# Quad 1's query and key stacks: loaded at the end of block 2 by two queues, into rooms of the down weights

### What does this kernel compute?

```python
def _L1_attn_ref(hidden_states, qkv_w, qkv_b, out_w, out_b):
    b, s, e = hidden_states.shape
    qkv = hidden_states @ qkv_w + qkv_b
    q, k, v = jnp.split(qkv, 3, axis=-1)
    ...
    q = _rope(q, cos, sin)
    k = _rope(k, cos, sin)
    scale = 1.0 / jnp.sqrt(jnp.asarray(D, dtype=hidden_states.dtype))
    scores = jnp.einsum('bqhd,bkhd->bhqk', q, k) * scale
    causal = jnp.tril(jnp.ones((s, s), dtype=scores.dtype))
    scores = scores + (1.0 - causal) * MASK_VAL
    probs = jax.nn.softmax(scores, axis=-1)
    ctx = jnp.einsum('bhqk,bkhd->bqhd', probs, v).reshape(b, s, e)
    return ctx @ out_w + out_b

x = x + _layernorm(_L0_attn_ref(_layernorm(x), ...))
x = x + _layernorm(_L0_ffn_ref(_layernorm(x), ...))
x = x + _layernorm(_L1_attn_ref(_layernorm(x), ...))
x = x + _layernorm(_L1_ffn_ref(_layernorm(x), ...))
```

### Which lines change?

Quad 1's stacks are loaded inside the second block, as the last thing that SyncE (keys) and ScalarE (queries) do there, after both have seen that quad 1's last columns are stored (b_q1). Before, SyncE issued all 12 loads as the first thing in the third block. The rooms for them are halves of the low and high down weights, which now outlive the block; quad 2's stacks get the other halves, quad 3's a room of their own. Other orders and counts are kept.

```diff
--- before.py
+++ after.py
@@ -200,10 +200,14 @@
 
 
 
+        down_h, down_l = (sb(f"down_{a}", [P, N_UP, E], F32R) for a in "hl")
+        q_rooms, k_rooms = ([a[:, k:k + N_UP // 2, :].rearrange("p k n -> p (k n)") for k in (N_UP // 2, 0)]
+                            for a in (down_h, down_l))
+        quad1_q, quad1_k = (a[0].bitcast(BF16).rearrange("p (h s) -> p h s", s=S) for a in (q_rooms, k_rooms))
+        c_ld = [sem(f"c_ld{u}") for u in range(4)]
         b_stack = whole.enter_context(ExitStack())
         mixed_st = sb("mixed_st", [P, TILES, 6], stack=b_stack)
         up_h, up_l = (sb(f"up_{a}", [P, KC, INT], F32R, stack=b_stack) for a in "hl")
-        down_h, down_l = (sb(f"down_{a}", [P, N_UP, E], F32R, stack=b_stack) for a in "hl")
         fc1_h, fc1_l = (sb(f"fc1_{a}", [P, KC, LAT], F32R, stack=b_stack) for a in "hl")
         lat_h, lat_l = (sb(f"lat_{a}", [P, N_LAT, E], F32R, stack=b_stack) for a in "hl")
         gate = sb("gate", [P, KC, NE], stack=b_stack)
@@ -837,6 +841,8 @@
                     sp.wait_ge(b_q0, 2 * 16)
                     load_stacks(sp, 0, None, quad0_k, slice(S - 2 * P, S), q0_half[2])
                     store_last(sp, 1)
+                    sp.wait_ge(b_q1, 2 * 16)
+                    load_stacks(sp, 1, None, quad1_k, slice(0, S), c_ld[1])
 
                 @block.vector
                 def _(dve):
@@ -1277,6 +1283,10 @@
                     act.wait_ge(b_q0, 2 * 16)
                     load_stacks(act, 0, quad0_q, None, LAST_COLS, q0_half[2])
                     store_last(act, 0)
+                    act.wait_ge(b_qo, (TILES // 2 - 1) * STORES * 16)
+                    act.wait_ge(b_dn, TILES)
+                    act.wait_ge(b_q1, 2 * 16)
+                    load_stacks(act, 1, quad1_q, None, slice(0, S), c_ld[1])
 
                 @block.tensor
                 def _(pe):
@@ -1562,8 +1572,10 @@
             return line["piece", n, p] + 1
 
         with ExitStack() as sc_:
-            qs = [quad0_q] + [sb(f"qs{u}", [P, QH, S], BF16, stack=sc_) for u in range(1, 4)]
-            ks = [quad0_k] + [sb(f"ks{u}", [P, QH, S], BF16, stack=sc_) for u in range(1, 4)]
+            q_rooms.append(sb("qs3", [P, QH * S // 2], F32R, stack=sc_)[:, :])
+            k_rooms.append(sb("ks3", [P, QH * S // 2], F32R, stack=sc_)[:, :])
+            qs, ks = ([first] + [a.bitcast(BF16).rearrange("p (h s) -> p h s", s=S) for a in rooms]
+                      for first, rooms in ((quad0_q, q_rooms), (quad0_k, k_rooms)))
             pt = sb("c_pt", [P, PT_RING, 512], stack=sc_)
             vs = sb("vs", [P, 4, TILES, QH * VW], stack=sc_)
             junk = sb("c_junk", [P, SLOTS, 512], BF16, stack=sc_)
@@ -1574,7 +1586,6 @@
             rec = sb("c_rec", [P, 3, TILES // 2 * QH], stack=sc_)
             raw = sb("c_raw", [P, 2, TILES // 2, QH, HD + 1], stack=sc_)
 
-            c_ld = [sem(f"c_ld{u}") for u in range(4)]
             c_one = sem("c_one")
             c_mp = sem("c_mp")
             c_mrow = sem("c_mrow")
@@ -1612,8 +1623,6 @@
                             sp.dma_start(qs[u][KR + j:KR + j + 1, :, :].rearrange("o h s -> o (h s)"),
                                          mp[:, j, :]).then_inc(c_mrow, 16)
 
-                    sp.wait_ge(b_q1, 2 * 16)
-                    load_stacks(sp, 1, qs[1], ks[1], slice(0, S), c_ld[1])
                     sp.wait_ge(b_vo, TILES * 16)
                     load_values(0, 0)
                     sp.wait_ge(b_ql, STORES * 16)
```

### Where does the old version spend its time?

The page is one execution under the profiler, slowest core; times in us unless marked ns, Lnnn a source line. Parts: engine busy times, 40 slices in busy tenths (PEclk is TensorE's granted clock), DMA queues, the critical chain, the costliest instruction groups (busy, mean ns, idle before and its releaser), DMA issues. The chain is left out here.

```text
span 635.8 us, 10261 instructions; the slowest of 8 cores (626.2 to 635.8 us)
## 1 busy us (share of the span) xinstructions
PE 582.8 (92%) x3378; PEld 350.8 (55%) x3378; DVE 474.5 (75%) x1193; ACT 281.8 (44%) x632; POOL 246.5 (39%) x381
## 2 busy tenths in 40 slices
PE   7988879999999988999755899999999999998996
PEld 3566547999999977888511343333434333324433
DVE  4679967756564697887787798999999899306884
ACT  1243332313131522223200486877878687893222
POOL 0689636215151505965604233342523325243000
PEclk8999978999999999999855699999999999998999
DMA  7622105500000020155639896472826402000000
GB/s 214 205 66 66 34 0 68 158 1 2 0 1 1 2 66 34 66 166 171 194 76 165 146 167 93 73 100 37 134 40 96 151 12 61 3 1 1 1 1 33
DMA packets 46027, 46.19 MB, mean 73 GB/s; under 512 B 7699, under 2 KB 32917, under 8 KB 45974
## 3 DMA queue, kind: packets, MB, share of 16 engines
q1 hardware_dynamic: 43328, 44.32, 31.7%
q10 hardware_dynamic: 2646, 1.21, 0.9%
HBM read 34.31 MB, written 11.01 MB: 71 GB/s over the span
## 5 line engine op out<-in xcount | busy, mean ns | idle before, releaser
L1711 ACT ACTIVATE c_pt<-psum 128x512 f32<-128x512 f32 (+3 forms) x384 | 158.2, 502 | 40.9 <-PE psum L1856 40.5
L186 DVE CUSTOM_DVE_ANT_0 c_junk<-psum,mixed 128x512 bf16<-128x512 f32 (+2 forms) x232 | 106.7, 490 | 9.9 <-PE psum L177 7.9
L1666 POOL TENSOR_SCALAR_AFFINE_SELECT c_pt<-c_pt 128x128 f32<-128x128 f32 x256 | 70.9, 292 | 84.1 <-ACT c_pt L1711 81.1
L189 DVE TENSOR_REDUCE row_mx<-psum 128x1 f32<-128x512 f32 x128 | 87.5, 684 | 15.8 <-PE psum L177 15.5
L177 PE MATMUL psum<-ks,qs 96*128 96x512 bf16 (+3 forms) x288 | 83.0, 339 | 5.9 <-DMA qs<-q_scr 5.7
L1856 PE MATMUL psum<-qs,ks 99*128 99x512 bf16 (+3 forms) x288 | 79.2, 328 | 2.8 <-DMA qs<-c_mp 2.6
L1878 PE MATMUL psum<-c_pt,vs 128*32 128x512 f32 (+3 forms) x768 | 78.7, 496 | 2.0 <-ACT c_pt L1711 2.0
L1856 PEld LDWEIGHTS psum<-qs,ks 99*128 99x128 bf16 x288 | 25.3, 97 | 50.2 <-ACT c_pt L1711 34.0
L1112 POOL TENSOR_TENSOR b_room<-b_room 128x256 f32<-128x256 f32 x32 | 22.0, 695 | 74.6 <-ACT b_room L1185 70.8
L177 PEld LDWEIGHTS psum<-ks,qs 96*128 96x128 bf16 x288 | 28.5, 99 | 36.9 <-DVE row_mx L186 13.5
L533 POOL TENSOR_TENSOR a_prod<-a_qkv 128x2048 f32<-128x2048 f32 x8 | 39.2, 4899 | 20.0 <-DVE a_qkv L389 20.0
(11 more groups left out here) (275 smaller groups left out, 1235.9 us busy)
## 6 DMA issues: line engine op xcount, KB each, us to landing
ks<-k_scr SPq DMA_DIRECT2D x36, 128.0 KB, 5.4
qs<-q_scr SPq DMA_DIRECT2D x36, 128.0 KB, 7.9
v_scr<-b_v SPq DMA_DIRECT2D x8, 512.0 KB, 3.7
vs<-v_scr SPq DMA_DIRECT2D x8, 512.0 KB, 9.7
stage<-in_w SPq DMA_DIRECT2D x6, 512.0 KB, 9.8
stage<-in_up SPq DMA_DIRECT2D x4, 512.0 KB, 11.2
stage<-in_down SPq DMA_DIRECT2D x4, 512.0 KB, 3.9
q_scr<-b_room SPq DMA_DIRECT2D x6, 256.0 KB, 3.0
```

The costliest lines, as they stand in the source:

```text
L186: return nc.vector.tensor_tensor_reduce(out=junk[:, 0:w], in0=psum_part[:, 0:w], in1=causal[:, 512 - w:512], scale=1.0, scalar=-3.4e38, op ...
L189: return nc.vector.tensor_reduce(most, psum_part[:, 0:w], X_AXIS, ALU.max)
L1666: nc.gpsimd.affine_select(out=blk, in_=blk, compare_op=ALU.is_ge, fill=0.0, base=0, pattern=[[1, P]], channel_multiplier=-1).then_inc(c_af, 1)
L1711: nc.scalar.activation(pt[:, p % PT_RING, 0:w], psum[:, line_bank[k], 0:w], ACT.Exp, scale=SCALE3).then_inc(c_ex, 1)
```

### What were the times without the change?

| | us |
|---|---|
| median of 3 executions | 634.82 |
| lowest, highest | 633.56, 650.62 |
| the profiled execution's own time | 637.74 |
| span of its slowest core (the others 626.2 to 634.3) | 635.8 |
| PE busy | 582.8 (92%) |
| DVE busy | 474.5 (75%) |
| ACT busy | 281.8 (44%) |
| POOL busy | 246.5 (39%) |

### What was expected?

Program order and DMA landings at the seam between second block and attention were taken to bound the kernel; a 5.4 us later barrier against 5.71 us of stack waiting put quad 0's step 0.3 us later: 635.2 us, range 632 to 639.5.

### What happened to the run time?

Slower: a run takes 1.1% more time than it did.

The changed kernel took 650.74 us (median of four executions, 648.76 to 654.89), and 641.26 and 640.6 us in two more; against the kernel before (634.82 and 633.56 us) these two give a ratio of 1.0106, 95% interval [1.0058, 1.0155]. Beside the kernel before on another chip the same code gave 1.0147 [1.0045, 1.025]; the undisturbed cores of that chip averaged 634.2 us for the changed kernel (34 spans) and 629.9 us before (58 spans), 4.2 us apart before rounding. The change costs about 1% (641.5 us by the first ratio), where 635.2 us was forecast.

The account below looks back on a forecast made before the run.

Parts of the forecast that it names:

- a barrier over all engines: Between second block and attention: SyncE and ScalarE reach it at 340.7 instead of before 334.87; all engines leave near 341.1.
- The small DMAs that carry quad 0's row maxima (its peaks): At the seam: issued until 355.1, they land in 1.8 us against 6.3 before, so at 357.
- quad 0's step begins 0.3 us later: End of the sum at the seam: the step begins at about 357.6, against 357.28 before.
- the barrier's 5.4 us: Behind the block's end: quad 0's last units, which started at 335.75, start about 5.4 us later.
- 5.71 us of waiting for quad 1's stacks: TensorE stands 5.71 us until 352.19 for quad 1's stacks; this wait is moved ahead of the barrier, not removed.
- The stacks have landed near 352: Quad 1's loads from two queues land near 352, so its 12 units run from about 351.9 to 357.3.
- The term of 2.7 us for six issues: Ahead of the barrier: SyncE and ScalarE each issue six loads in 2.7 us, from 338.0 to 340.7.
- a way to 640 us: Strongest slower path: stacks, sharing DMA engines with stores and values, land well after 352; the 5.4 us stay in full.
- 1 us from a sooner rise of TensorE's clock: Across the seam the clock stands at half; unbroken work from 341 on may give 1 us back.

### Why was the prediction wrong?

**What held.** The prediction said that the second block and the attention are parted by a barrier over all engines, that SyncE and ScalarE would reach it some 6 us later because they now wait for quad 1's stores and issue six DMAs each ahead of it, and that TensorE's last score units of quad 0, the first thing behind the barrier, would start later by nearly as much, 5.4 us. So it came: GpSimd, whose first instruction of the third block waits for no data, started it 23.0 us after quad 0's first scores before the change and 28.9 and 29.4 us after them in two traces of the changed kernel (averages of eight cores). The last units started 24.4 us after the first scores before, 29.1 and 29.6 us after them in the changed kernel, and TensorE's idle time ahead of them was now ended by the block's end. The small DMAs that carry quad 0's row maxima (its peaks) did land sooner, as forecast: their median from issue to landing fell from 3.6 to 2.4 us on the average core.

**Where it failed: "quad 0's step begins 0.3 us later".** Quad 0's step is the point where TensorE computes its scores again with the maxima taken off. It began 43.8 us after the first scores before, and 46.0 and 46.1 us after them in the changed kernel: 2.2 and 2.3 us later on the average core. Counted from the first issue of quad 1's loads, as all figures below, it is 3.2 and 2.7 us. Three terms of the sum were wrong.

1. The wait to be won was read on one core. The forecast set the barrier's 5.4 us against 5.71 us of waiting for quad 1's stacks, taken from the slowest core of the trace. On the eight cores of that trace this wait is 1.4 to 5.7 us, 3.6 us on average. The last units started 5.7 and 5.6 us later in the changed kernel; what can be paid back is each core's own wait, so some 2 us had to stay. With one queue instead of two, and the barrier held by the same wait for the stores and six issues, the step came 1.9 us later than before: that is the barrier's part. With one more wait ahead of the barrier and the loads as before, the barrier was left 3.1 us later, the last units started 1.9 us later and the step 0.6 us later.

2. "The stacks have landed near 352", that is, no later than with one queue. They landed later: the last one 15.6 and 14.8 us after the first issue in the changed kernel, 12.5 us before. With rooms and barrier alike, queries and keys on one queue left TensorE waiting 2.5 to 5.4 us, on two queues 4.9 to 7.4 us; the last stack landed 12.9 us and 15.3 us after the first issue. The DMA engines, busy in either case, moved 172 GB/s on one queue and 144 GB/s on two, on the average of eight cores. So the changed kernel still waits 1.1 and 0.6 us for stacks that it issues ahead of the barrier. The Trainium skill, "DMA: Bandwidth & Descriptors", section "Issuing engines are not separate DMA queues", has it that DMAs of all issuing engines run on the same 16 DMA engines and interleave; the trace agrees that no bandwidth is won (144 against 172 GB/s), and shows some lost. The term of 2.7 us for six issues was too small as well where both queues issue at once: it held on ten of the sixteen cores of the changed kernel's two traces and was 2.9 to 5.5 us on the six others, so that the barrier was left 3.7 and 3.6 us after the first issue on average, with one queue 3.1 us.

3. The sum ended at quad 0's step. The loads of quads 2 and 3 start when quad 0's peaks have landed, and quad 1's peaks queue behind them on SyncE. Before, this left TensorE 0.5 us of waiting for quad 1's peaks on average, in the two traces of the changed kernel 1.2 and 2.1 us (4.2 us on one core), and from quad 1's to quad 2's maxima it took 29.0 and 30.9 us instead of 28.2 us. With quad 1's peaks issued ahead of quad 3's loads it took 27.7 to 27.9 us on all cores. The slack is seen in the start times: quad 0's step began 1.4 us after the first of quad 2's loads was issued in the kernel before, 0.7 and 0.3 us after it in the changed one. The loads moved by 3.9 and 3.8 us, more than the computation that has to cover them. Over eight of the nine traces, all with the peaks behind the loads, the two go together: with 1.1 to 1.7 us of slack it took 28.1 to 28.4 us, with 0.7 us 29.0, with 0.4 us 29.8, with 0.3 us 30.9, and where the loads came 0.3 us behind the step's start, 31.1 us.

The prediction also named a way to 640 us: stacks that land well after 352 us, with the barrier's 5.4 us kept in full. The executions of 640.6 and 641.26 us are not that path come true. Its first half happened, its second did not (2 to 3 us of the 5.4 reached the step), and the loss at quad 1's peaks, which the prediction did not have, made up the rest.

**The clock gave nothing back.** The prediction hoped for 1 us from a sooner rise of TensorE's clock. On an undisturbed core of the changed kernel the granted clock was still 0.50 (1.2 GHz) from 355 to 360 us and 0.96 from 362 to 364 us, on the slowest core before 0.50 from 357 to 360 us and 1.00 (2.4 GHz) from 362 to 364 us; from the step's start to quad 1's maxima it took 23.8 us before and 23.8 and 23.9 us after.

**The main cause**, then, is the block's barrier, left about 6 us later because of loads that were to come early, against an average wait of 3.6 us that they could save. With the loads of both queues moved back behind the barrier, undisturbed cores (granted clock 0.935 or above) took 3.5 us less than in the changed kernel on the same chip (630.7 against 634.2 us) and 0.8 us more than before the change. With the barrier held and one queue they took 2.2 us more than before on their chip. The second queue, with which the same loads land 2.4 us later, costs about 1 us more at the step. At the step the two cover each other: with the barrier released and both queues kept it came 20.4 us after the first issue, against 20.8 and 20.3 us in the changed kernel; with the barrier held and one queue at 19.5 us, before the change at 17.6 us. Behind them come 0.8 to 2.7 us at quad 1's peaks, which follow from the step and the loads having moved: with the peaks ahead of quad 3's loads undisturbed cores took 2.7 us less than in the changed kernel with only the load of quad 0's values held back, on the same chip (631.8 against 634.4 us). The sum of 4.0 and 5.6 us to quad 3's maxima stands against 4.2 us between the undisturbed cores' spans (629.9 and 634.2 us on one chip).

**What stays open.** Why two queues move less with DMA engines as busy wasn't found: the load of quad 0's values was not it, as with the values held until the stacks had landed the last stack still took 15.2 us on average. Nor is it all the queue's doing, as one queue with the barrier held moved 158 GB/s. How much of the loss is the second queue's is not settled: with loads on two queues behind the barrier the one trace has quad 3's maxima 3.1 us later than before, where undisturbed cores in whole executions (23 spans) were only 0.8 us longer. That the extra at quad 1's peaks comes from the slack, and not from the rooms, rests on the traces: with the new rooms and the loads behind the barrier it took 28.4 us on one queue and 28.2 us on two, as before the change. A cost of the rooms of about 1 us is not excluded (undisturbed cores 631.3 against 629.9 us).

### What carries over to other kernels?

Before a load is moved ahead of a barrier, count what the issuing queue waits for and how long it issues: every engine pays for that, while only the engine that waited for the load can win, and no more than its wait, which is to be read on all cores and not on the slowest one. Where the DMA engines are already busy, as here, expect no bandwidth from spreading one set of loads over two queues; here it landed the last of them 2.4 us later. And follow a moved wait one step further, to the loads that hang on it and to the small transfers that queue behind them.

### What did the runs show of the hardware that was not expected?

Twelve loads of 128 KB, in stretches of the trace in which over half of the packets are under 2 KB: on one queue the DMA engines moved 172 GB/s on the average of eight cores (134 to 196), on two queues at once 144 GB/s (126 to 187), at a mean busy share of 1.03 in both. The loads landed 0.8 us apart on one queue and 1.0 us apart on two. Six issues, 2.7 us on most cores with one queue (3.6 us at most), took 2.9 to 5.5 us on six of the sixteen cores of the changed kernel's two traces, where two queues issued at once. Of three DMAs of 8 KB the last landed 3.1 to 3.3 us after the first issue when they were issued ahead of the second quad's bulk loads, and behind two quads' bulk loads on the same queue they released TensorE up to 7.3 us after the first issue.
